# Copying the key stacks in longer rows and in awaited lots of two transfers

### Which function is being tuned?

```python
x = x + jnp.tanh(g_xattn[L]) * xattn_ref(_layernorm(x), ctx_1024, ctx_1024, Wq, bq, Wk, bk, Wv, bv, Wo, bo)
x = x + jnp.tanh(g_ffn[L]) * ffn_ref(_layernorm(x), ...)
...
q = split_heads(query @ Wq.T + bq)      # 100 queries, 16 heads of 16
k = split_heads(key @ Wk.T + bk)        # 361 keys
scores = jnp.einsum('bhqd,bhkd->bhqk', q, k) / np.sqrt(HEAD_DIM)
weights = jax.nn.softmax(scores, axis=-1)
```

### What does the change do?

A transfer used to copy one part of one half of the channels (128 partitions, one row of 722 bf16 values, 1,444 bytes, each); sixteen of them made a stack and all were issued at once. Now a transfer copies both halves (one row of 2,888 bytes a partition), so eight make a stack. The stack keeps both halves of a head group next to each other in a row, and the scores read their place accordingly. After every second transfer SyncE waits until all issued so far have landed, so nothing behind it in its program is issued until then. The first stack is issued after the load of the fourth pass of layer 0.

```diff
--- before.py
+++ after.py
@@ -47,6 +47,7 @@
 Q_PART = (0, 0, 0, 1, 1, 1, 2, 2)
 K_PART = (0, 1, 2, 0, 1, 2, 0, 1)
 STACK = len(Q_PART)
+LOT = 2
 SLOTS3_WIDTH = NB * E * GROUPS * GROUP

 OVER = 6
@@ -284,8 +285,12 @@

     M.kT0 = parts_over("keys_high", 8 * NB * CE)[:, :].rearrange("p (m t) -> p m t", m=8)
     keys = sb("keys", [128, 8 * NB * CE])
-    M.kstack = keys[0:16 * STACK, 0:8 * NB * C].bitcast(BF16).rearrange("p (h t) -> p h t", h=HEADS)
+    def stack_in(home):
+
+        return home[0:16 * STACK, 0:8 * NB * C].bitcast(BF16).rearrange("p (h x) -> p h x", h=8)
+
     M.slot.append(keys[:, 0:SLOT_WIDTH])
+    M.kstack = [None] + [stack_in(keys)] * 3

     moved = parts_over("slots_and_moved", SLOTS3_WIDTH + NB * E * S + 4 * NB * D)
     M.slots = moved[0:S, 0:SLOTS3_WIDTH].rearrange("p (b e g c) -> p b e g c", b=NB, e=E, g=GROUPS)
@@ -538,12 +543,14 @@
         n = slot_number(e)
         sp.dma_start(M.slot[n][:, 0:2 * KD * H_OF[3]], A["experts3"][e]).then_inc(M.slot_loaded[n], 16)

-    def stack_keys():
-
+    def stack_keys(L):
+
+        sp.wait_ge(M.k_parts.sem, M.k_parts.at(str(L)))
         for s in range(STACK):
-            for m in range(KD):
-                sp.dma_start(M.kstack[16 * s:16 * s + 16, 8 * m:8 * m + 8, :], M.kparts[:, K_PART[s], m, :])\
-                    .then_inc(M.k_stacked, 16)
+            sp.dma_start(M.kstack[L][16 * s:16 * s + 16, :, :], M.kparts[:, K_PART[s], :, :].rearrange("p m t -> p (m t)"))\
+                .then_inc(M.k_stacked, 16)
+            if s % LOT == LOT - 1:
+                sp.wait_ge(M.k_stacked, 16 * (STACK * (L - 1) + s + 1))

     def load_small(names):
         for name, shape, dt, same in small_loads():
@@ -580,8 +587,6 @@
     sp.wait_ge(M.filled.sem, M.filled.at("out0.1"))
     for half in range(2):
         load_half(0, 2, half)
-    sp.wait_ge(M.k_parts.sem, M.k_parts.at("1"))
-    stack_keys()

     def wait_pass(L, p):
         wait_copied(sp, M, L, p)
@@ -591,6 +596,7 @@
     wait_pass(0, 0)
     for half in range(2):
         load_half(0, 3, half)
+    stack_keys(1)
     wait_pass(0, 1)
     load("matrices_2", M.wset[0][:, :], A["matrices2"])
     wait_pass(0, 2)
@@ -603,8 +609,7 @@
     load("cos", M.cos, A["cos"])
     load("sin", M.sin, A["sin"])

-    sp.wait_ge(M.k_parts.sem, M.k_parts.at("2"))
-    stack_keys()
+    stack_keys(2)
     for p in range(2):
         wait_pass(1, p)
         for half in range(2):
@@ -612,9 +617,8 @@
     wait_quad(sp, M, 1, PASSES[1] - 1, QUADS - 1)
     load("matrices_3", M.wset[1][:, :], A["matrices3"])

-    sp.wait_ge(M.k_parts.sem, M.k_parts.at("3"))
     sp.wait_ge(M.filled.sem, M.filled.at(f"s2.{HEADS_ALL - 1}"))
-    stack_keys()
+    stack_keys(3)
     for p in range(2):
         wait_pass(2, p)
         for half in range(2):
@@ -759,7 +763,8 @@
             k = [buf[:, h // 2, b * CE:(b + 1) * CE] for buf in (M.kT0, M.kT0_low)]
             split_products(name, bank(M, name)[0:S, 0:CE], [(*q, *k)])
         else:
-            l, r = M.qstack[:, h, b * S:(b + 1) * S], M.kstack[:, h, b * C:(b + 1) * C]
+            start = (h // 8 * NB + b) * C
+            l, r = M.qstack[:, h, b * S:(b + 1) * S], M.kstack[L][:, h % 8, start:start + C]
             fill(name, [(bank(M, name)[0:S, 0:C], l, r, True, True)])

     def turn_probs(L, hh):
@@ -823,7 +828,7 @@
             keep_busy(BUSY_PHASE)
             for name, _ in stack_units(L, 0):
                 empty(name)
-            pe.wait_ge(M.k_stacked, 16 * STACK * KD * L)
+            pe.wait_ge(M.k_stacked, 16 * STACK * L)
         for hh in range(AHEAD):
             scores(L, hh)
         if L == 0:
```

### What did one profiled run look like?

How to read it: one execution, slowest core, us unless ns; L and a number is a source line. 1 busy time by engine, 2 the same in 40 slices (tenths; PEclk the granted TensorE clock), 3 DMA queues, 4 the chain that set the end, 5 groups by cost and what they waited for, 6 DMA issues and landing times.

```text
span 560.2 us, 11829 instructions; the slowest of 8 cores (544.4 to 560.2 us)
## 1 busy us (share of the span) xinstructions
PE 484.4 (86%) x4544; PEld 328.9 (59%) x4544; DVE 318.3 (57%) x862; ACT 249.5 (45%) x645; POOL 85.3 (15%) x70
## 2 busy tenths in 40 slices
PE   2999999889989998996778797898959799997695
PEld 2988878553324776775623366677525348775552
DVE  3768757178434458771575347665636456764522
ACT  3531545216534247672123324765525443865221
POOL 0401870032000056120230000023100000000000
PEclk9999999868878888586777898999979999999699
DMA  7720032997999910000059984003994978005070
GB/s 189 219 90 4 6 99 56 310 310 83 112 319 326 315 36 2 1 2 1 0 65 114 306 276 149 3 2 44 112 241 173 350 265 310 1 2 197 30 288 29
DMA packets 17483, 76.13 MB, mean 136 GB/s; under 512 B 3904, under 2 KB 11409, under 8 KB 13076
## 3 DMA queue, kind: packets, MB, share of 16 engines
q1 hardware_dynamic: 17428, 75.38, 49.5%
HBM read 66.30 MB, written 0.20 MB: 119 GB/s over the span
## 4 chain that ended last, share of the span: by engine, by line
PE 71%; DVE 9%; issue 7%; DMA 6%; ACT 5%; DVEq 2%; ACTq 0%; SPq 0%
PE ring L664 31%; PE ring L679 13%; PE wide L791 7%; PE wide L962 6%; DMA expert_weights<-in_experts 5%; PE wide L817 3%; PE ring L986 3%; PE wide L810 2%; PE ring L962 2%; DVEq L1932 2%; DVE queries_or_hidden L1537 1%; DMA expert_weights<-in_wk 1%; PE ring L911 1%; DVE negmax L1529 1%; PE ring L741 1%
## 5 line engine op out<-in xcount | busy, mean ns | idle before, releaser
L679 PE MATMUL ring<-ident,weights 100*121 100x100 f32 x384 | 68.8, 291 | 8.0 <-ACT weights L1207 7.9
L1154 ACT ACTIVATE queries_or_hidden<-ring 128x256 f32<-128x256 f32 (+4 forms) x83 | 36.3, 441 | 82.4 <-PE ring L664 63.5
L679 PEld LDWEIGHTS ring<-ident,weights 100*121 100x121 f32 x384 | 57.3, 197 | 16.4 <-ACT weights L1207 12.1
L1537 DVE COPY queries_or_hidden<-ring 121x300 f32<-121x300 f32 x96 | 44.5, 463 | 32.5 <-PE ring L679 27.1
L1529 DVE TENSOR_REDUCE negmax<-ring 100x1 f32<-100x361 f32 x96 | 49.0, 524 | 11.5 <-PE ring L664 11.2
L1207 ACT ACTIVATE weights<-scores_kept,negmax 100x361 f32<-100x361 f32 x64 | 38.0, 594 | 36.5 <-DVE negmax L1526 32.8
L817 PE MATMUL wide<-ident 128*128 128x112 bf16 x424 | 43.2, 231 | 0.0
L1207 ACT ACTIVATE weights<-ring,negmax 100x361 f32<-100x361 f32 x64 | 35.9, 564 | 15.1 <-DVE negmax L1529 15.1
L664 PE MATMUL ring<-wide_values,queries_or_hidden 128*32 128x256 f32 x480 | 38.3, 439 | 3.0 <-issue 3.0
L1912 DVE COPY wide_values<-expert_weights 128x512 f32 x78 | 36.0, 514 | 8.0 <-issue 4.5
L791 PE MATMUL wide<-queries_or_hidden,values 121*32 121x100 f32 x576 | 37.4, 270 | 2.8 <-ACT queries_or_hidden L1154 1.4
(11 more groups left out here) (312 smaller groups left out, 939.5 us busy)
## 6 DMA issues: line engine op xcount, KB each, us to landing
expert_weights<-in_experts SPq DMA_DIRECT2D x18, 2048.0 KB, 13.5
expert_weights<-in_experts SPq DMA_DIRECT2D x8, 1536.0 KB, 18.8
keys<-key_parts SPq DMA_DIRECT2D x48, 180.5 KB, 12.1
matrices<-in_matrices SPq DMA_DIRECT2D x2, 1280.0 KB, 10.9
keys<-in_experts SPq DMA_DIRECT2D x1, 2048.0 KB, 8.3
expert_weights<-in_matrices SPq DMA_DIRECT2D x1, 1280.0 KB, 20.8
expert_weights<-in_wk SPq DMA_DIRECT2D x2, 512.0 KB, 7.5
expert_weights<-in_wv SPq DMA_DIRECT2D x2, 512.0 KB, 9.3
```

Source lines behind the costliest of these rows:

```text
L679: op = pe.transpose(o, i, ident[0:rows, 0:rows])
L1154: act.activation(dst, src, fn, **kw).then_inc(done.sem, done.one(name))
L1537: dve.tensor_copy(M.probsT[:, hh % 4, :], bank(M, name)[0:KP, 0:KT * S]).then_inc(done.sem, done.one(name))
```

### How long did it take before?

| | kernel before |
|---|---|
| median of three runs | 562.48 us (554.43 to 562.51) |
| profiled execution: its time / span of the slowest core | 561.95 us / 560.2 us |
| spans of the cores | 544.4 to 560.2 us |
| mean granted TensorE clock of the cores | 0.888 to 0.937 |
| PE busy / DVE / ACT / POOL | 484.4 us (86%) / 57% / 45% / 15% |
| share of the chain that ended last: PE / "issue" / DMA | 71% / 7% / 6% |
| DMA queue q1 (all of the kernel's transfers) | 17428 packets, 75.38 MB, 49.5% |
| DMA queues of instructions, q8 and q14 | 37 and 18 packets, 0.61 and 0.15 MB |
| the 48 stack transfers | 180.5 KB each |

### Faster or slower?

Run time went up by 1.2%.

The changed kernel takes 563.02 us (560.63 to 566.58), the kernel before, on the same chips, 558.42 us (553.46 to 565.38). The ratio is 1.0115, with a 95% interval of 1.0091 to 1.014: slower by 1.15%, clear of its uncertainty. (The medians and ranges are over all twenty runs of each kernel; the ratio compares fast runs alone, without those in the chip's slower state, so it is not the quotient of the medians.) The profiled execution took 562.4 us.

What follows compares the result with a forecast made beforehand. The prediction took TensorE to set the end where the change acts, with the stacks' effect on the queues on the path. It summed 562.5 - 9 - 2 + 2 = 553.5 us, range 544 to 562 us.

Steps and rivals of the forecast that it cites:

- Two thirds of 13.9 us of unexplained stops go: 9 us.: Slowest core's waits at 153, 299, 313 and 409 us, while stacks fill the queues: about two thirds go, gaining 9 us.
- The first stack's place behind the fourth pass gives 2 us.: Layer 0: the stack no longer stands before the fourth pass's load, 2 us more gained beyond the stop already counted.
- A stack takes 28 to 36 us in four lots.: Each lot: 4.5 to 6.5 us of transfer plus 2.5 us of start and landing; before, a stack took 26 us.
- In layers 0 and 1 that has slack.: The 28 to 36 us a stack takes in lots costs nothing in layers 0 and 1.
- 2 us of the gain go back in layer 2.: In layer 2 the stack's lots hold back the loads of the last two passes: 2 us lost.
- The strongest way to a slower time, 567 us: Lots take 9.5 us, layer 2's last loads land some 6 us later, stops stay; slower by over 2%: chance 0.06.

Runs made afterwards that it cites:

- the first four experiments: Changed kernel without waits: 560.09 us; with first stack before the fourth pass's load: 565.62 us; with both edits: 557.33 us; with waits at the first stack only: 562.87 us.

### Why was the prediction wrong?

The forecast was 553.5 us, faster by 1.6%, and the kernel became slower by 1.15% (563.02 us beside 558.42 us). The main cause: SyncE stands 46.6 us in the waits of the first stack (138.7 to 185.3 us on core 1, with the 3 MB of the fourth pass ahead of it in the queue), and what it issues behind them lands late, by about as much time as the removed stops had cost. On core 1 the matrices of layer 2 are issued at 185 us instead of 154 us; between the end of mixture 0 and the first scores TensorE waits for them, and that gap grew from 16.1 to 24.8 us (mean of the cores). The 8 MB of weights of layer 1 are issued from 186 us on instead of 171 us, and right behind them, at 189 us instead of 185 us, the tables cos and sin. They land at about 221 us; in the kernel before they had landed by 203 us. GpSimd's rotation of the keys, which needs them, so falls into the part of attention 1 in which VectorE counts pairs: a VectorE step of 169 ns took 2.48 us beside it, and attention 1 grew from 60.2 to 66.1 us. Issuing cos and sin ahead of those 8 MB, with the waits kept, brought attention 1 to 59.0 us and the time to 0.9994 of the kernel before (0.9961 to 1.0026). The waits bring gain and loss together: without them the stops came back, the gap and most of the growth of attention 1 went, and the time was 560.09 us (1.0091 of the kernel before, 1.0054 to 1.0129). With the first stack back in its old place as well, and only the longer rows kept, it was 557.33 us (1.002, 0.9968 to 1.0071).

Point by point:

- *Two thirds of 13.9 us of unexplained stops go: 9 us.* The direction was right and the size too small. All of them went, on every core: 3.9 us in mixture 0, 5.9 us in mixture 1 and 6.3 us in mixture 2 (means of the cores). The gain in the first two was 7.9 and 9.3 us, more than the stops, and the sum left that out: behind a stop of 5.74 us the granted clock was 0.50 for 6 us (core 0), and it was 1.00 there in the changed kernel. In a kernel without the waits, a stop of 5.7 us at 300 us and one of 5.9 us at 398 us were back, so it is the waits that remove them and not the long rows.
- *The first stack's place behind the fourth pass gives 2 us.* By itself it gave nothing, as there was nothing to win: in mixture 0 of the kernel before TensorE waited 0.2 us for transfers (mean of the cores). Without waits mixture 0 ended at 184.1 us, beside 183.8 us with the stack in its old place, and the time was 1.0091 against 1.002 of the kernel before. With waits it is worth much: with the stack in front of the fourth pass the load of that pass was issued at 169 us instead of 138 us, and the time was 565.62 us.
- *A stack takes 28 to 36 us in four lots.* Right for the second and the third: 8.7 us a lot, 35 us on core 1. The first took 46.6 us there, since its first lot stood behind the 3 MB of the fourth pass, which the new place puts ahead of it and the sum left out. The upper estimate of a lot was the right one: it ran at 114 GB/s, as the short rows had at 113 GB/s.
- *In layers 0 and 1 that has slack.* This is the step that failed. I looked at when the stack is wanted and not at what SyncE issues after it. The term was put at nothing, and it measured 8.7 us ahead of attention 1 and 5.9 us in it. The matrices of layer 2, issued at 154 us before on core 1, now came at 185 us, and TensorE stood 9.8 us for them there; GpSimd's rotation, which needs the tables, started 10 to 23 us later on the eight cores. In layer 1 the matrices of layer 3 landed at 359 us on core 1 (28.05 us after issue), and attention 2 was 5 us longer there.
- *2 us of the gain go back in layer 2.* Right in sign and far too small. TensorE's waits for the experts' weights in mixture 2 went from 2.9 to 11.8 us (means of the cores), so 8.9 us went back there; that is more than the 6.3 us of stops that had gone, and mixture 2 took 70.4 us beside 69.5 us.
- *The strongest way to a slower time, 567 us: lots of 9.5 us, last loads of layer 2 some 6 us later, and stops that stay.* Half of it occurred: the last passes were late as just said, but the lots took 8.7 us and no stop stayed. The rest of the loss came by a route that the prediction did not name.

Two late loads hid each other. With the matrices alone ahead of the stack, the gap before attention 1 closed from 24.8 to 15.4 us, and attention 1 grew from 66.1 to 76.6 us, because ScalarE waits in order, 21.00 us on core 1, for sums that come out of the rotation; the kernel took 565.42 us. Of the two only the tables' load paid alone. A kernel with both loads early and the waits kept was not run, so how much of the 17 us of gain could be kept is open.

In the timed runs, the mean of the eight spans was 548.0 us for the kernel before (16 runs, taken with the first four experiments) and 553.8 us for the changed one, and the slowest core lay 11 us and 17 us above the fastest. That this wider spread is the odd cores' later landings (28.05 us for the matrices of layer 3 on core 1; attention 2 took 48.0 to 52.4 us on cores 1, 3, 5 and 7, and 47.4 us on 0, 2, 4 and 6) is read from one trace and was not tried.

### What carries over to other kernels?

An awaited transfer holds everything behind it in the issuing engine's program: before adding such a wait, list each later load with its first reader, and move the small ones that are wanted soon (here 0.7 MB of tables) ahead of the large ones. Follow a load past its first reader as well: on most cores it was not GpSimd's delay that cost, but what GpSimd then ran beside. And a saved stop is a gain only if the next thing that ends last moves too: of two late loads, taking back the one gained nothing (565.42 us) and the other the whole loss (556.03 us).

### What did the runs show of the hardware?

**VectorE is held by GpSimd.** An addition of two 100 x 8 operands took 169 ns alone and 2,478 ns beside a GpSimd multiplication of 2.75 us, and ended with it; a second two-operand step (100 x 96) took 1.85 us instead of 0.26 us, while the reduction of one operand from PSUM kept its 0.53 us beside GpSimd. The Trainium skill (SBUF — State Buffer, section Who interferes with whom) states that a VectorE instruction with two SBUF inputs contends with a GpSimd instruction that reads SBUF, and that the lock is exclusive: whoever issues first keeps it, and the other fully blocks. The trace agrees: the step started 0.29 us after GpSimd's and ran until its end.

**A stack goes at the speed of its bytes.** 2.96 MB (8 x 361 KB) in rows of 1,444 or of 2,888 bytes move at 113 and 114 GB/s, where weights to 128 partitions reached 308 GB/s and more (430 to 446 us before). A row of 1,444 bytes took 229 ns and one of 2,888 bytes 400 ns (medians of the packets of those sizes in the two traces, cores 4 and 1): twice the bytes, 1.75 times the time. The Trainium skill (SBUF — State Buffer, section Door 1: The DMA port swizzle) gives 104 GB/s as measured at 1 MiB for a transfer that reaches partitions 0 to 15; each transfer here writes 16 partitions. The rates of this case are near that figure, and no run here wrote a stack in another shape.

**Behind a stop of TensorE the granted clock fell.** On core 0 of the kernel before, TensorE did nothing for 5.74 us (from 297.92 us on); the granted clock was 0.97 from 299 to 302 us and 0.50 (1.2 GHz) from 302 to 308 us. In the changed kernel TensorE worked through the same stretch and the clock was 1.00.

**An instruction packet waits behind the rows in the queue.** In the kernel before, core 4, the stop from 408.74 to 414.39 us holds the one packet of the instruction queue q8 between 396 and 414 us (packets, MB, share of 16 engines, over 408.7 to 414.4 us):

```profile
q1 hardware_dynamic: 402, 0.74, 112.6%
q8 instruction: 1, 0.02, 1.8%
```

The other three stops of that core (at 153, 299 and 313 us) have such a packet too, which starts at 152.3, 297.4 and 314.0 us and takes 1.2 to 1.9 us. The changed kernel shows where in the queue it stands. On core 1 such packets start at 157.1, 166.0 and 174.8 us and end at 158.5, 167.7 and 176.5 us, and the first three lots of the first stack land at 159.0, 167.8 and 176.5 us: the packet is the last thing of its lot. Leaving out each core's very first lot, which has the fourth pass's load ahead of it, 75 of 88 lots hold a packet of q8, and in 66 it ends within 0.5 us of the lot's landing. Read this way, with two transfers queued a packet waits for one lot at the most, and with sixteen (or eight undivided ones) for what is left of the stack. With two queued, the stops were gone from all cores; without the waits they were back. That a stop is TensorE waiting for this packet is argued from these coincidences; the trace doesn't say whose instructions a packet carries.
